# Expert weights split during the attention and kept in DRAM, dense slices three deep

**Trace summary.** The page is one execution under the profiler, slowest core; times in us unless marked ns, Lnnn a source line. Parts: engine busy times, 40 slices in busy tenths (PEclk is TensorE's granted clock), DMA queues, the critical chain, the costliest instruction groups (busy, mean ns, idle before and its releaser), DMA issues.

```text
span 1012.5 us, 16347 instructions
## 1 busy us (share of the span) xinstructions
PE 861.6 (85%) x5081; PEld 560.7 (55%) x5081; DVE 672.6 (66%) x1322; ACT 479.9 (47%) x787; POOL 542.6 (54%) x611
## 2 busy tenths in 40 slices
PE   4699489998999788999699989899877859599987
PEld 4477344454544344444354445455566748488876
DVE  8667399888877567887577949564336527355636
ACT  3355101564555354465265656657453334266642
POOL 7867260387576386648576786553345061334434
PEclk9999768999999889999899999999978779799999
DMA  6355996142217740425742000020242121233326
GB/s 210 123 173 203 211 147 74 49 105 60 63 47 128 122 110 2 106 60 90 108 105 60 21 23 17 19 75 24 78 137 105 43 74 42 74 101 107 99 91 201
DMA packets 83831, 93.24 MB, mean 92 GB/s; under 512 B 20195, under 2 KB 71078, under 8 KB 82598
## 3 DMA queue, kind: packets, MB, share of 16 engines
q1 hardware_dynamic: 80346, 83.84, 34.4%
q0 software_dynamic: 3408, 8.43, 2.4%
HBM read 44.55 MB, written 48.60 MB: 92 GB/s over the span
## 4 chain that ended last, share of the span: by engine, by line
PE 34%; issue 27%; POOL 21%; DVE 7%; DMA 7%; ACT 3%; SPq 2%; POOLq 0%; DVEq 0%; ACTq 0%
POOL qkp L912 6%; PE mx L1731 5%; PE st L1825 4%; PE o L1839 4%; DMA sn<-nmr 3%; POOL avp L949 3%; POOL hrows L1014 3%; POOL avp L931 2%; DVE mxp L1367 2%; PE pg L1918 2%; PE pu L1907 1%; DMA ain<-sa 1%; PE pg L1919 1%; PE pg L1920 1%; POOL qksb L868 1%
## 5 line engine op out<-in xcount | busy, mean ns | idle before, releaser
L1367 DVE TENSOR_REDUCE mxp<-mx 128x1 f32<-128x512 f32 (+3 forms) x576 | 352.0, 655 | 123.9 <-PE mx L1731 90.6
L1156 ACT ACTIVATE pt<-st 128x1024 f32<-128x1024 f32 (+3 forms) x320 | 275.6, 894 | 185.0 <-PE st L1825 106.5
L1731 PE MATMUL mx<-ks,qs 128*128 128x512 f32 (+3 forms) x640 | 249.4, 441 | 4.3 <-DVE mxp L1367 2.3
L1825 PE MATMUL st<-qs,ks 128*128 128x512 f32 (+3 forms) x640 | 209.3, 406 | 48.1 <-ACT pt L1156 31.7
L1731 PEld LDWEIGHTS mx<-ks,qs 128*128 128x128 f32 x640 | 126.2, 205 | 130.6 <-DVE mxp L1367 101.2
L1825 PEld LDWEIGHTS st<-qs,ks 128*128 128x128 f32 x640 | 118.0, 196 | 77.8 <-ACT pt L1156 43.6
L1839 PE MATMUL o<-pt,v 128*17 128x512 f32 (+3 forms) x1280 | 149.2, 538 | 0.0
L912 POOL TENSOR_TENSOR qkp<-ain 128x256 f32<-128x256 f32 (+1 forms) x64 | 97.3, 1552 | 44.9 <-DMA ain<-sa 44.9
L931 POOL TENSOR_TENSOR avp<-aexp,ain 128x256 f32<-128x256 f32 (+1 forms) x64 | 79.9, 1280 | 72.7 <-ACT aexp L1195 72.7
L949 POOL TENSOR_TENSOR avp<-avp 128x128 f32<-128x128 f32 (+2 forms) x144 | 92.8, 675 | 0.0
L1044 POOL DMA_INDIRECT yrows<-xin,wid x39 | 37.9, 972 | 69.0 <-ACT xin L1245 69.0
(11 more groups left out here) (260 smaller groups left out, 1631.5 us busy)
## 6 DMA issues: line engine op xcount, KB each, us to landing
hrows<-pad SPq DMA_DIRECT2D x17, 1032.0 KB, 7.6
sa<-asb SPq DMA_DIRECT2D x16, 384.0 KB, 3.1
ain<-sa SPq DMA_DIRECT2D x16, 384.0 KB, 3.4
ctxin<-hrows SPq DMA_DIRECT2D x39, 128.0 KB, 2.0
qs<-sq SPq DMA_DIRECT2D x18, 256.0 KB
ks<-sq SPq DMA_DIRECT2D x18, 256.0 KB
sq<-sth SPq DMA_DIRECT2D x16, 256.0 KB, 2.3
sq<-stl SPq DMA_DIRECT2D x16, 256.0 KB, 2.7
```

The costliest lines, as they stand in the source:

```text
L1156: act.activation(pt[:, s % 2, pr, :, off:CH], st[pr][:, :, off:CH], ACT.Exp).then_inc(exped, 1)
L1367: dve.tensor_reduce(mxp[:, u % 2, r, pairs[0]:pairs[-1] + 1, e, k0 // CH], mx[BANK_AT["piece", i] % 3][:, 0:w * len(pairs)].rearrange("p ( ...
L1731: last = pe.matmul(bank[:, n * w:(n + 1) * w], qs[g % 2][:, pair, e, q0:q0 + P], ks[g % 2][:, pair, k0:k0 + w], start=True, stop=not diagonal)
L1825: last = pe.matmul(st[pr][:, e, off:CH], ks[g % 2][:, pr, kb * P:(kb + 1) * P], qs[g % 2][:, pr, e, c * CH + off:(c + 1) * CH], start=True ...
```

**Timings so far.**

| | us |
|---|---|
| median of 3 runs | 1020.66 |
| lowest, highest | 1018.23, 1023.67 |
| the profiled execution, its own time | 1014.31 |
| its span in the trace | 1012.5 |
| PE busy | 861.6 (85%) |
| DVE busy | 672.6 (66%) |
| POOL busy | 542.6 (54%) |
| ACT busy | 479.9 (47%) |
| mean granted TensorE clock, share of full | 0.931 |

**Task.**

```python
# token attention: for each token, 16 heads attend to each other (16 x 16, causal)
A = jnp.einsum('blhd,blgd->blhg', q, k); A = softmax(where(causal, A, -inf))
out = jnp.einsum('blhg,blgd->blhd', A, v)
# block "ffn": sequence attention (16 heads of 16, RoPE, causal), then a mixture of experts
x = x + ctx @ wo
h = _rms(x, w_ln2).reshape(B * S, H)
probs = softmax(h @ w_router)                  # 8 experts
top_w, top_i = jax.lax.top_k(probs, 2)
y = (silu(h @ w_gate_e) * (h @ w_up_e)) @ w_down_e     # 176 inner columns each
routed = sum over the two chosen experts of top_w * y
sh = silu(h @ w_sh_gate) * (h @ w_sh_up) @ w_sh_down   # 704 inner columns, all tokens
x = x + routed + sh * sigmoid(h @ w_sh_eg)
```

**Patch.** Each of the 17 weight slices (11 of experts, 6 shared) is loaded, split and written back to DRAM (`wsp`) during the attention's steps, one for each 8.75 steps: the high part by ACT, the low by POOL behind each token tile. Shared slices are read back near the attention's end, expert weights in one set of ten DMAs later. The activation buffers `act_h`/`act_l` of a dense slice become three, and `down` trails `gate_up` by three slices. Side work that needs no PSUM bank runs behind the slice's own work; the router's choice works on logits, and the weights are computed in a step apart. `S_FIRST`, the slices ahead of the blocks, goes from 18 to 21; the last three are interleaved with the last blocks, and their downs follow. The block's rows and their weight and id come in one DMA, into eight buffers.

```diff
-STAGES_AHEAD = 4
-SPLIT_AT = [NS - 14, NS - 12, NS - 8, NS - 5]
+ORDER = [EXP_SL + i for i in range(NSH)] + list(range(EXP_SL))
+def split_step(n, after):
+    return 35 * n // 4 + after
+RAW_AT = {split_step(n, 1): n for n in range(NIC)}
+HI_AT = {split_step(n, 6): n for n in range(NIC)}
+OUT_AT = {split_step(n, 16): n for n in range(NIC)}
+SHARED_AT = {NS - 10: 0, NS - 9: 1, NS - 6: 2, NS - 5: 3, NS + 1: 4, NS + 2: 5}
...
-        S_FIRST, S_ALL = NSH * (NCH - 1), NSH * NCH
+        S_FIRST, S_ALL = NSH * (NCH - 1) + NSH // 2, NSH * NCH
+        def slice_buf(n):
+            return n % 3 if n < S_FIRST else S_ALL - 1 - n
...
# SP
+            def load_shared(i):
+                for k, dst in enumerate((mh[i], ml[i])):
+                    sp.dma_start(dst.bitcast(F32), wsp[k, EXP_SL + i].rearrange("p (a n) -> p a n", a=6)).then_inc(st_in[i // 2], 16)
+            def load_experts(k, wide, down):
+                for a in range(4):
+                    sp.dma_start(wide[:, a, :].rearrange("p (i n) -> p i n", n=P).bitcast(F32),
+                                 wsp[k, 0:EXP_SL, :, a * P:(a + 1) * P].rearrange("i p n -> p i n")).then_inc(ge_in, 16)
+                rows88 = wsp[k].rearrange("i p n -> (i p) n")[0:NEXP * MOE_I, 4 * P:6 * P]
+                sp.dma_start(down[:, :, :].bitcast(F32), rows88.rearrange("(j q) n -> q j n", q=HALF_I)).then_inc(ge_in, 16)
+                if s in RAW_AT:
+                    n = RAW_AT[s]
+                    if n >= 2:
+                        sp.wait_ge(w_out[n % 2], 32 * (n // 2))
+                    sp.dma_start(mraw[:, n % 2, :, :], wmoe[ORDER[n]].rearrange("p (a n) -> p a n", a=6)).then_inc(m_in[n % 2], 16)
+                if s in OUT_AT:
+                    n = OUT_AT[s]
+                    sp.wait_ge(m_lo, n + 1)
+                    for k, src in enumerate((mhi[:, n % 2, :, :].bitcast(F32), mraw[:, n % 2, :, :])):
+                        sp.dma_start(wsp[k, ORDER[n]].rearrange("p (a n) -> p a n", a=6), src).then_inc(w_out[n % 2], 16)
-                sp.dma_start(blk[b % 3], hrows[bass.ds(first, P), 0:D]).then_inc(hb_in[b % 3], 16)
-                sp.dma_start(wid[:, b, :], hrows[bass.ds(first, P), D:ROW]).then_inc(hb_in[b % 3], 16)
+                sp.dma_start(blk[b % 8], hrows[bass.ds(first, P), :]).then_inc(hb_in[b % 4], 16)
# POOL, at the end of each token tile, and once more after the last
+            def lo_of_stage(n, par):
+                pool.wait_ge(m_hi, n + 1)
+                raw = mraw[:, par, :, :]
+                pool.tensor_tensor(raw.bitcast(F32R), raw, mhi[:, par, :, :].bitcast(F32), ALU.subtract).then_inc(m_lo, 1)
# ACT, in the attention's steps
-                if s in SPLIT_AT:
-                    act.wait_ge(a_done, NT)
-                    hi_of_stage(SPLIT_AT.index(s))
+                if s in HI_AT:
+                    hi_of_stage(HI_AT[s])
# ACT, dense slices (DVE alike, with shared_lo)
             for n in range(S_FIRST):
-                run_side(n, side_act)
+                run_side(n, side_act, True)
                 shared_act(n)
-                if n == 0:
-                    act.wait_ge(att_end, 2)
-                for _ in range(SPLITS.get(n, 0)):
-                    hi_of_stage(ahead)
-                    ahead += 1
-                shared_hi(n)
+                if n >= 1:
+                    shared_hi(n - 1)
+                run_side(n, side_act, False)
+            shared_hi(S_FIRST - 1)
# PE
-                if n >= 2:
-                    down(n - 2)
-                run_side(n, side_pe)
+                if n >= 3:
+                    down(n - 3)
+                run_side(n, side_pe, True)
                 gate_up(n)
+            down(S_FIRST - 3)
             down(S_FIRST - 2)
-            down(S_FIRST - 1)
...
+                if n == 0:
+                    down(S_FIRST - 1)
...
+                if n >= NBLK:
+                    pe.wait_ge(bs_step, min(NBLK, n - 1))
+                    pe.wait_ge(bl_ready, NBLK)
+                    gate_up(S_FIRST + n - NBLK)
             pe.wait_ge(ysb_ready, NBLK)
             for n in range(S_FIRST, S_ALL):
-                if n >= S_FIRST + 2:
-                    down(n - 2)
-                gate_up(n)
-            down(S_ALL - 2)
-            down(S_ALL - 1)
+                down(n)
# DVE, the end (POOL now adds chunk 0 alone)
+            shared_lo(S_ALL - 1)
+            for c in range(1, NCH):
+                dve.wait_ge(yc_in[c], 32)
+                dve.wait_ge(sh_done, min(c + 1, NCH))
+                rt4 = res[:, tiles_of(c), :]
+                dve.tensor_tensor(rt4, rt4, yback[c][:, 0, :, :], ALU.add).then_inc(yd_added, 1)
+                dve.wait_ge(yd_added, 2 * c - 1)
+                dve.tensor_tensor(rt4, rt4, yback[c][:, 1, :, :], ALU.add).then_inc(yd_added, 1)
```

More of the change, by code:

```diff
@@ L138 @@
 MAX_STEP = [-1 if AHEAD >= e else next(s for s in range(NS) if GIVEN[s][-1] >= e) for e in PIECE_END]
-STAGES_AHEAD = 4
-SPLIT_AT = [NS - 14, NS - 12, NS - 8, NS - 5]
[L145 to L151, removed]
+ORDER = [EXP_SL + i for i in range(NSH)] + list(range(EXP_SL))
[5 more added lines that the diff above has]
+SHARED_AT = {NS - 10: 0, NS - 9: 1, NS - 6: 2, NS - 5: 3, NS + 1: 4, NS + 2: 5}
 EARLY_AFTER = 6
-EARLY_WORK = {0: "turn_ctx0", 1: "turn_ctx1", 2: "proj_a", 3: "proj_b", 6: "normalise", 7: "turn_h0", 8: "turn_h1", 9: "copy_rows",
-              10: "logits", 11: "softmax", 13: "largest", 14: "second", 15: "ranks"}
-NEXT_WORK = {8: "turn_ctx0", 9: "turn_ctx1", 10: "proj_a", 11: "proj_b"}
+EARLY_WORK = {0: "turn_ctx0", 1: "turn_ctx1", 2: "proj_a", 3: "proj_b", 4: "squares", 6: "normalise", 7: "turn_h0", 8: "turn_h1",
+              9: "copy_rows", 10: "logits", 11: "largest", 12: "second", 13: "softmax", 14: "ranks", 15: "weights"}
+NEXT_WORK = {8: "turn_ctx0", 9: "turn_ctx1", 10: "proj_a", 11: "proj_b", 12: "squares"}
 TURNS = {}
@@ L301, in block_program @@
         s3 = ExitStack()
+        mh, ml = [None] * NSH, [None] * NSH
+        for i in range(NSH - 2, NSH):
+            mh[i] = sb(f"mh{i}", [P, 6, P], F32R, s3)[:, :, :]
+            ml[i] = sb(f"ml{i}", [P, 6, P], F32R, s3)[:, :, :]
         woh = sb("woh", [P, KC, D], F32R, s3)
@@ L330, in block_program @@
         slots = sb("slots", [P, 2, 8], mybir.dt.uint32, s3)
-        rs4 = {n: sb(f"rs_{n}", [P, 4], F32, s3) for n in ("mx", "sum", "rec", "m1", "k1", "m2", "k2")}
+        rs4 = {n: sb(f"rs_{n}", [P, 4], F32, s3) for n in ("mx", "sum", "k1", "k2")}
         sg = sb("sg", [P, NCH, 4], F32, s3)
@@ L348, in block_program @@
         act_l = sb("act_l", [P, 2, CH], F32R, s3)
+        slice_h, slice_l = [act_h[:, i, :] for i in range(2)], [act_l[:, i, :] for i in range(2)]
         guh = sb("guh", [P, 4, NEXP * MOE_I], F32R, s3)
@@ L352, in block_program @@
         dnl = sb("dnl", [HALF_I, 2 * NEXP, D], F32R, s3)
[L354 to L360, removed]
+        sb("spare", [P, 64], F32, s3)
+        for i in range(NSH - 2):
+            mh[i] = sb(f"mh{i}", [P, 6, P], F32R, s3)[:, :, :]
+            ml[i] = sb(f"ml{i}", [P, 6, P], F32R, s3)[:, :, :]
+        rows.append(sb("rows1", [P, 4, 2, ROW], F32, s3))
+        slice_h.append(sb("act_h2", [P, CH], F32R, s3)[:, :])
+        slice_l.append(sb("act_l2", [P, CH], F32R, s3)[:, :])
         tab = sb("tab", [P, 2, NBLK], mybir.dt.int32, s3)
-        wid = sb("wid", [P, NBLK, 2], F32, s3)
         s3.close()
@@ L367, in block_program @@
         x1 = [rows[i][:, :, 1, 0:D] for i in range(2)]
-        blk = [ctxin[:, i, :] for i in range(3)]
+        blk = [rows[0][:, i // 2, i % 2, :] for i in range(8)]
         ysb = [xin[:, i, :] for i in range(3)]
@@ L468, in block_program @@
         a_done = sem("a_done")
-        att_end = sem("att_end")
+        w_out = [sem(f"w_out{i}") for i in range(2)]
+        st_in = [sem(f"st_in{i}") for i in range(NSH // 2)]
+        ge_in = sem("ge_in")
         ws_in = sem("ws_in")
@@ L510, in block_program @@
         sh_done = sem("sh_done")
-        hb_in = [sem(f"hb_in{i}") for i in range(3)]
+        hb_in = [sem(f"hb_in{i}") for i in range(4)]
         bt_done = sem("bt_done")
@@ L571, in block_program @@
         PREPARE = {0: [("normalise", 1)], 1: [("turn_h0", 1), ("turn_h1", 1), ("copy_rows", 1)],
[L572 to L577, removed]
+                   2: [("turn_ctx0", 2), ("turn_ctx1", 2)], 3: [("logits", 1), ("largest", 1)],
+                   4: [("proj_a", 2), ("proj_b", 2), ("second", 1), ("squares", 2), ("softmax", 1)],
+                   5: [("ranks", 1), ("weights", 1)], 6: [("normalise", 2)],
+                   7: [("turn_h0", 2), ("turn_h1", 2), ("copy_rows", 2)], 8: [("turn_ctx0", 3), ("turn_ctx1", 3)],
+                   9: [("logits", 2), ("largest", 2)],
+                   10: [("proj_a", 3), ("proj_b", 3), ("second", 2), ("squares", 3), ("softmax", 2)],
+                   11: [("ranks", 2), ("weights", 2)], 12: [("normalise", 3)],
```

(124 more changed lines are left out.)

195 lines of the change are left out of this document (74 added, 121 removed).

**After the run.** New time over old: 0.9622, so faster.

The kernel after takes 989.77 us (median; 977.25 to 996.83) where the kernel before takes 1019.53 us: a ratio of 0.9622, 95% interval 0.9573 to 0.9671. Two of its four runs fell in a slower state of the chip: the medians rest on all runs, the ratio on the fast ones alone. When both kernels were timed again, the kernel after took 984.41 us against 1019.37 us, ratio 0.9653, interval 0.9623 to 0.9683. The profiled execution took 986.73 us, its span is 984.9 us.

The account below looks back on a forecast made before the run. PE was taken to bound the part after the attention, though not full: -34 idle, +15.5 slices, +6 gate_ups, -8 tail, -6 clock, together -27; attention +7; sum -20 to -25 us, likeliest 997 us, range 976 to 1014.

Parts of the forecast that it names:

- the largest term: After the attention: PE's waits on chains of small steps shrink, leaving 12 of 46 idle us, -34 us.
- The change attacks all of these: After the attention: PE's waits for act_l (16.9 us), seenb (11.3), block rows (9.3) and lt (5.2) all shrink, -34 us.
- Three slices moved in, +15.5 us: Stage before the blocks: three more slices, at the tail's rate of 29.8 us for nearly six, add 15.5 us.
- The clock, -6 us: After the attention: the granted clock of 0.87 rises with a busier PE, estimated -6 us.
- Three gate_ups between the blocks, +6 us: Between the last blocks: the three gate_ups placed there cost +6 us.
- The tail, 33 to 25 us: After the last block: the end is set by yrows' loads, then adds and the store, 25 us from 33, -8.
- The attention, +7 us: In the attention: 17 ACT copies and 17 POOL subtractions, with three times the weight traffic, show in part, +7 us.
- The rival of the prediction: Attention: each split costs its full 0.93 + 1.81 us, +47 us, about 1039 us; slower by over 0.5% given 0.06.

**Why the prediction was right, and where it was not.**

**The direction and the size.** I forecast 997 us and -20 to -25 us; measured were 989.77 us, or -29.8 us, and -35.0 us when the kernel was timed again (984.41 against 1019.37 us). The kernel is faster, as said, and by somewhat more. That the total came this close is in part luck: as told below, the largest term was right in size and wrong in what it was put down to.

**The main cause.** Taking the weight splits out of the dense stage is nearly the whole gain. With only that done to the kernel before (weights copied unsplit, everything else as before, so the kernel does not split at all) it took 984.65 us, and its dense stage fell from 149.5 to 115.3 us. From the first dense slice to the end it takes 249.9 us, where the kernel before takes 283.1 and the kernel after 248.0 and 247.4: 33.2 of some 35 us. Nor is it the splits' work: with the same copies and subtractions put back on scratch data (those on DVE a third narrower), waiting for no load and no other engine, the kernel took 991.08 us and the stage 118.9 us. So 3.6 us of the 34.2 are work, and the other 30.6 us went with the splits' waits (one trace of each kernel; what the clock gave is within them). The largest of them was traced: ACT, in the middle of a slice's chain, waited 14.92 us for a raw weight, whose load waited for POOL to free the buffer, and POOL was issuing eight row scatters; PE then waited 12.6 us for that slice. With the splits gone PE's waits in the stage fell from 15.9 to 2.1 us for the slices' activations, from 11.3 to 6.8 for the second choice of the router, from 5.2 to nothing for its logits, and from 8.4 to 2.7 ahead of the first block's rows; how the splits held up the last three was not followed back. The same 626 matmuls took 102.15 us and not 107.05, at a granted clock of 0.94 where it had been 0.84.

**"The change attacks all of these."** The prediction took 34 of 46 idle us away and gave four reasons at once: a third activation buffer, router steps behind the slices, splits out of the stage, more slices in front of the blocks. The total held: PE's idle time in the dense stage, counted from its first gate matmul, fell from 42.5 to 7.7 us. The attribution did not. Without the splits alone it is already 13.2 us. With depth and order undone and the splits still away, the kernel took 984.48 us, its idle time in the stage was 6.2 us, and its 21 slices took 118.7 us (121.3 and 120.3 in two traces of the kernel after). The side waits that I had counted for the order, such as the 11.3 us for seenb, a step of the router's second choice, fell to 6.8 us with the splits' departure alone, the old order kept.

**Three slices moved in, +15.5 us.** As PE's work this was not too much, as time in the stage it was. With six slices behind the blocks again PE was busy 95.34 us in the stage and not 113.65, 18.3 us less, but the stage was only 4.7 us shorter, because a wait of 12.2 us for the first block's rows came back; the total was 989.19 us, which the intervals do not separate from the kernel after. The prediction had counted the cover of that wait within its 34 us, so the two terms have to be read together: -24.5 us with the clock, measured -28.2.

**The clock, -6 us.** About right: the splits' departure alone gave 4.9 us for the same matmuls.

**Three gate_ups between the blocks, +6 us.** Measured +1.4 us: PE was busier by 4.0 us there (96.19 to 100.19) and its idle time fell from 4.8 to 2.2 us, at a granted clock of 1.00 after 0.96.

**The tail, 33 to 25 us.** Measured 32.6 to 24.3. It is the read of yrows (the blocks' results) and then DVE's adds, as said: in the last 40 us the DMA row is full from 965 to 980 us, DVE waits 7.82 us for the first of the loads, and from 972.24 to 982.3 us it adds almost without a gap, with one wait of 0.31 us for a load. The DMA row of 945:985 in 40 slices and DVE's timeline:

```profile
DMA  1030030301000010000599999999999999970590
```
```profile
972.24 1.95 DVE L1648 TENSOR_TENSOR res<-res,guh 128x1024 f32<-128x1024 f32 x1 [7.82 <-DMA guh<-yrows]
...
978.15 1.23 DVE L1648 TENSOR_TENSOR res<-res,gul 128x1024 f32<-128x1024 f32 x1 [0.31 <-DMA gul<-yrows]
979.41 1.22 DVE L1650 TENSOR_TENSOR res<-res,gul 128x1024 f32<-128x1024 f32 x1
980.67 1.66 DVE L1601 SCALAR_TENSOR_TENSOR res<-py,sg,res 128x256 f32<-128x256 f32 x4
```

**The attention, +7 us.** The first pair of traces shows +7.5 us, but no run bears out the reason given (engine time on ACT and POOL). POOL's subtractions are as long as estimated, 1834 ns for 1.81 us, and ACT's copies a tenth shorter, 840 ns for 0.93 us, in the kernel after (busy, mean ns, idle before and its releaser):

```profile
L969 POOL TENSOR_TENSOR mraw<-mraw,mhi 128x768 fp32r<-128x768 f32 x17 | 31.2, 1834 | 10.7 <-ACT mhi L1141 10.7
L1141 ACT ACTIVATE mhi<-mraw 128x768 fp32r<-128x768 f32 x17 | 14.3, 840 | 20.7 <-DMA mraw<-wmoe 20.7
L918 POOL TENSOR_TENSOR amask<-alog,cmask 128x256 f32<-128x256 f32 x16 | 11.7, 730 | 64.5 <-DVE alog L1402 64.5
```

POOL's 31.2 us went largely into gaps: its wait ahead of amask fell from 83.4 to 64.5 us. With the splits of the attention replaced by plain copies the attention still ended at 739.0 us, against 735.9 to 744.0 us in four traces with them. PE's waits for ACT's exponentials are longer in all of those four, 35.7 to 37.5 us against 29.4 to 31.7 in the four traces without these splits, and its waits for qs (rows that go through DRAM) shorter, 10.2 to 15.6 against 16.0 to 21.4; the sums, 50.1 and 48.7 us in the mean, hardly differ. The largest single piece is a wait of PE of 12 us instead of 7 behind an ACT copy that waited 14.5 us for its load, and a wait for qs of 4 us fell away beside it, so that some 2 us of it are left. The rival of the prediction, that each split costs its full time here (+47 us; it said 1039 us in all, and its own terms give 1041), is out.

**Left open.** How much of the attention's +5 to +7.5 us is the splits, how much the scatter between executions. Depth and order were undone together, and only with the splits gone: whether a deeper pipeline would have covered the splits' waits had they stayed between the slices, and whether the two offset each other, was not run. The new choice on logits and the joint load of the block rows were not tested by themselves.

**What to carry to other kernels.**

Work that is off the critical path may still sit in its queue. Before a pipeline is deepened, look for the instruction in the middle of a stage's chain whose releaser is a load or buffer that this stage doesn't need, and follow it back over the engines; here the splits' waits (for scatters, subtraction, load, copy) cost 30.6 us and the instructions themselves 3.6 us. Take one part of a change at a time before crediting it: the deeper pipeline and the new order looked like causes and, with the splits gone, were worth nothing that could be measured.

**What the runs showed of the hardware that I had not expected.**

The granted clock of the dense stage was 0.84 with PE busy 72% of it (107.05 of 149.5 us) and 0.94 with PE busy 89% (102.15 of 115.3), for the same matmuls: with the waits removed they took 4.9 us less as well. The blocks ran at 0.95 to 0.98 in the four kernels with 18 slices ahead of them, and at 1.00 in three traces with 21 slices ahead.

Fetching the expert weights doubled, in runs of 512 B, had no visible price in the kernel after: the DMA share of the dense stage rose from 0.25 to 0.51 and no wait of PE names these loads.

The end of the attention scattered between 735.9 and 744.0 us over four traces of the same instructions, in the same order as PE's waits for rows on their way through DRAM (qs from sn: 10.2, 13.9, 14.7 and 15.6 us in all, for 735.9, 738.5, 742.5 and 744.0; likewise 16.0, 16.3, 19.4 and 21.4 us for 730.9, 733.3, 738.9 and 739.0 in the four without splits in the attention), so that a difference of 5 us there can't be read from one pair of traces.
